# A patch tokenizer with its operands as pairs of 2-byte floats under a power of two per token tile

## What was changed

The patches and the token weights become f16 pairs. The weights get one power of two, from their peak, like the other weights: the maximum is taken on VectorE in the preparation, and the splits of the token weights move behind the scales. The patches get a power of two for each tile of 128 tokens. VectorE takes the largest magnitude of each partition of a tile (`patch_peaks`), a matmul with a matrix of ones sums those over the partitions, which bounds the peak and puts the sum in all partitions (`patch_bounds`, placed behind query tile 2 of the step before), and VectorE makes the two powers of two out of the exponent bits in six operations that each wait for the one before (`patch_scales`). ScalarE and VectorE apply the scale as they split, and the addition of the bias multiplies by its inverse. The bound is written into spare columns of the bank of the content scores.

```diff
@@
 PIECE = -(-DC * D // PIECES)
-QKV, OUT, GATE, FOLD, ATTN, BETA = range(6)
+TOK, QKV, OUT, GATE, FOLD, ATTN, BETA = range(7)
 PEAKS, POWERS = BETA + 1, ATTN + 1
@@
                 act.activation(out_turned[:, c, :], out_ps[:, c % 2, :], ACT.Copy).then_inc(out_turns, 1)
-            act.wait_ge(tok_in, 16)
+            act.wait_ge(scaling, 12)
             for c in range(KC):
-                act.activation(sb["tok_hi"][:, c, :], tok_raw[:, c, :], ACT.Copy).then_inc(his, 1)
-            act.wait_ge(scaling, 12)
+                act.activation(sb["tok_hi"][:, c, :], tok_raw[:, c, :], ACT.Copy, scale=sb["up"][:, TOK:TOK + 1].bitcast(F32)).then_inc(his, 1)
             for c in range(DC):
@@
             magnitude(row_peak[:, QKV:QKV + 1], gamma_peak[:])
-            for c in range(KC):
-                dve.wait_ge(his, c + 1)
-                dve.tensor_sub(sb["tok_lo"][:, c, :], tok_raw[:, c, :], sb["tok_hi"][:, c, :].bitcast(F32)).then_inc(los, 1)
+            dve.wait_ge(tok_in, 16)
+            magnitude(row_peak[:, TOK:TOK + 1], tok_raw[:].rearrange("p c n -> p (c n)"))
             dve.wait_ge(gap_mm, 1)
@@
             dve.wait_ge(scaling, 12)
+            for c in range(KC):
+                dve.wait_ge(his, c + 1)
+                dve.scalar_tensor_tensor(out=sb["tok_lo"][:, c, :], in0=tok_raw[:, c, :], scalar=sb["up"][:, TOK:TOK + 1].bitcast(F32),
+                                         in1=sb["tok_hi"][:, c, :], op0=ALU.mult, op1=ALU.subtract).then_inc(los, 1)
             for c in range(DC):
@@
-            pe.wait_ge(peaked, 7)
+            pe.wait_ge(peaked, 8)
             pe.transpose(peak_ps[0:PEAKS, 0, 0:P], row_peak[:], sb["ident"][:]).then_inc(peaks_mm, 1)
@@
         x_raw = sb["x_raw"]
-        x_hi = buf("x_hi", [P, TPG, KC * P], F32R)
-        x_lo = buf("x_lo", [P, TPG, KC * P], F32R)
+        x_hi = buf("x_hi", [P, TPG, KC * P], F16)
+        x_lo = buf("x_lo", [P, TPG, KC * P], F16)
+        x_peaks = buf("x_peaks", [P, TPG])
+        x_bound = buf("x_bound", [P, TPG])
+        x_exponent = buf("x_exponent", [P, 2, TPG], I32)
+        x_scale = buf("x_scale", [P, 2, TPG])
+        h_scale = buf("h_scale", [P, TPG])
         h = buf("h", [P, TPG, D])
@@
+        X_STEPS = 6
+        bound_ps = ac_ps[:, 0, GTOK + TPG * IMAGES:GTOK + TPG * IMAGES + TPG]
         qkv_down, gate_down = (sb["down"][:, k:k + 1].bitcast(F32) for k in (QKV, GATE))
@@
+            def patch_bounds(g):
+                hold_until(pe, [(s["x_peaked"], TPG * g + TPG)], pe_passed)
+                pe.matmul(bound_ps, sb["ones"][:], x_peaks[:], start=True, stop=True).then_inc(s["x_bound_mm"], 1)
@@
-            def position_scores(g, bank):
+            def position_scores(g, bank, last):
                 if bank == 0:
-                    hold_until(pe, [(s["qk_ready"], 2 * DC * g + DC),
-                                    (s["logits_read"], g)], pe_passed)
+                    hold_until(pe, [(s["qk_ready"], 2 * DC * g + DC), (s["logits_read"], g),
+                                    (s["x_scaling"], X_STEPS * g + X_STEPS + 1)][:2 if last else 3], pe_passed)
                 for t in range(TPG):
@@
                     query_key(i, e)
-                position_scores(i, 0)
-                position_scores(i, 1)
+                    if not last and e == 2:
+                        patch_bounds(i + 1)
+                position_scores(i, 0, last)
+                position_scores(i, 1, last)
                 query_key(i, DC + 1)
@@
+            patch_bounds(0)
             tokenize(0, True, (0, 1, 2))
@@
             def patches_hi(g, t):
-                act.wait_ge(x_loaded[t], 16 * g + 16)
+                if t == 0:
+                    act.wait_ge(s["x_scaling"], X_STEPS * g + X_STEPS - 1)
                 wait(act, s["tok_mm"], TPG * g - TPG + t + 1)
-                act.activation(x_hi[:, t, :], x_raw[:, t, :], ACT.Copy).then_inc(s["x_his"], 1)
+                act.activation(x_hi[:, t, :], x_raw[:, t, :], ACT.Copy, scale=x_scale[:, 0, t:t + 1]).then_inc(s["x_his"], 1)
@@
+            def patch_peaks(g):
+                for t in range(TPG):
+                    dve.wait_ge(x_loaded[t], 16 * g + 16)
+                    dve.tensor_reduce(x_peaks[:, t:t + 1], x_raw[:, t, :], axis=AX.X, op=ALU.max, apply_absolute_value=True
+                                      ).then_inc(s["x_peaked"], 1)
+            def patch_scales(g):
+                done = X_STEPS * g
+                dve.wait_ge(s["x_bound_mm"], g + 1)
+                dve.tensor_copy(x_bound[:], bound_ps).then_inc(s["x_scaling"], 1)
+                hold_until(dve, [(s["x_scaling"], done + 1)], dve_passed)
+                dve.tensor_scalar(x_exponent[:, 0, :], x_bound[:].bitcast(I32), 23, None, ALU.arith_shift_right).then_inc(s["x_scaling"], 1)
+                hold_until(dve, [(s["x_scaling"], done + 2)], dve_passed)
+                dve.tensor_scalar(x_exponent[:, 1, :], x_exponent[:, 0, :], LEAST_EXPONENT, -23, ALU.max, ALU.add).then_inc(s["x_scaling"], 1)
+                hold_until(dve, [(s["x_scaling"], done + 3)], dve_passed)
+                dve.tensor_scalar(x_exponent[:, 0, :], x_exponent[:, 1, :], -1, 245, ALU.mult, ALU.add).then_inc(s["x_scaling"], 1)
+                hold_until(dve, [(s["x_scaling"], done + 4)], dve_passed)
+                dve.tensor_scalar(x_scale[:].bitcast(I32), x_exponent[:], 23, None, ALU.logical_shift_left).then_inc(s["x_scaling"], 1)
+                hold_until(dve, [(s["x_scaling"], done + 5)], dve_passed)
+                dve.scalar_tensor_tensor(out=h_scale[:], in0=x_scale[:, 1, :], scalar=ROW_SCALE * ROW_SCALE,
+                                         in1=sb["down"][:, TOK:TOK + 1].bitcast(F32).broadcast_to([P, TPG]), op0=ALU.mult, op1=ALU.mult
+                                         ).then_inc(s["x_scaling"], 1)
...
                 dve.wait_ge(s["x_his"], TPG * g + t + 1)
-                dve.tensor_sub(x_lo[:, t, :], x_raw[:, t, :], x_hi[:, t, :].bitcast(F32)).then_inc(s["x_los"], 1)
+                dve.scalar_tensor_tensor(out=x_lo[:, t, :], in0=x_raw[:, t, :], scalar=x_scale[:, 0, t:t + 1], in1=x_hi[:, t, :],
+                                         op0=ALU.mult, op1=ALU.subtract).then_inc(s["x_los"], 1)
@@
                     wait(dve, s["resid_ready"], TPG * g)
-                dve.tensor_add(h[:, t, :], wide_ps[:, (t + 1) % 2, :], sb["tok_b"][:]).then_inc(s["h_ready"], 1)
+                dve.scalar_tensor_tensor(out=h[:, t, :], in0=wide_ps[:, (t + 1) % 2, :], scalar=h_scale[:, t:t + 1], in1=sb["tok_b"][:],
+                                         op0=ALU.mult, op1=ALU.add).then_inc(s["h_ready"], 1)
                 dve.wait_ge(s["h_ready"], TPG * g + t + 1)
@@
                 piece_peak(i)
+                if not last:
+                    patch_peaks(i + 1)
+                    patch_scales(i + 1)
                 if not last:
@@
             dve.memset(resets[:, :, 0:1], 0.0)
+            patch_peaks(0)
+            patch_scales(0)
             for t in range(TPG):
@@
                 chunks = KC if name == "tok" else DC
-                hold(first, f"{name}_hi", [P, chunks, cols // chunks], F32R if name == "tok" else F16)
-                hold(first, f"{name}_lo", [P, chunks, cols // chunks], F32R if name == "tok" else F16)
+                hold(first, f"{name}_hi", [P, chunks, cols // chunks], F16)
+                hold(first, f"{name}_lo", [P, chunks, cols // chunks], F16)
             hold(first, "ones", [P, P])
```

More of the change, by code:

```diff
@@ L392, in tower @@
         x_loaded = sb["x_loaded"]
-        names = """x_his x_los tok_mm h_ready stats_ready coef_work coef_ready u_ready resid_ready uT_mm w_his w_los
+        names = """x_peaked x_bound_mm x_scaling x_his x_los tok_mm h_ready stats_ready coef_work coef_ready u_ready resid_ready uT_mm w_his w_los
             qk_mm qk_ready bd_mm bd_ready bd_stored bd_shifted v_mm v_ready ac_mm sum_ready max_ready centred exped
```

## The computation

```python
h = einsum('bsk,ek->bse', patches(x), tok_w) + tok_b        # k = 768, e = 512
w = layernorm(h)
wn = layernorm(w) * gamma + beta                            # inside the attention
q, k, v = split(einsum('ibd,ed->ibe', wn, Wqkv))            # 8 heads of 64
score = einsum(q + r_w_bias, k) + rel_shift(einsum(q + r_r_bias, r_k))
h = h + w + einsum('ibe,de->ibd', softmax(score / 8) @ v, Wo)
xf = layernorm(h)
route = argmax(softmax(xf @ switch_w.T + switch_b))         # 16 experts, capacity 1.2 N / 16
h = h + where(kept, xf @ expert_w[route].T + expert_b, xf) * route_prob
```

## Where the time went without the edit

| what | number |
|---|---|
| median time | 3230.47 us |
| profiled execution | 3234.36 us, span 3232.5 us |
| granted TensorE clock, mean | 0.989 of full speed |
| TensorE busy | 3117.9 us (96%) |
| VectorE, ScalarE, GpSimd busy | 62%, 38%, 32% |
| tokenizer's matmuls, f32, 128x512 | 3 x 864, 413, 396 and 396 ns |
| output projection's matmuls, f16, 128x512 | 3 x 576, 380, 379 and 379 ns |
| split of one patch tile on VectorE | 972 ns, x144 |
| six f32 transposes of 128x128 in the tower | 0.88 us |
| small integer operations of VectorE in the preparation | 0.17 us, started 0.20 us apart |
| TensorE's first wait for a split patch tile | 10.3 us, once |

### One profiled run, no edit

How to read it: one execution, slowest core, us unless ns; L and a number is a source line. 1 busy time by engine, 2 the same in 40 slices (tenths; PEclk the granted TensorE clock), 3 DMA queues, 4 the chain that set the end, 5 groups by cost and what they waited for, 6 DMA issues and landing times. The chain is left out here.

```text
span 3232.5 us, 75912 instructions
## 1 busy us (share of the span) xinstructions
PE 3117.9 (96%) x29424; PEld 1954.9 (60%) x29424; DVE 1994.5 (62%) x3469; ACT 1229.7 (38%) x1915; POOL 1048.3 (32%) x1874
## 2 busy tenths in 40 slices
PE   4999999999999999999999999999999948999998
PEld 4666666666666666666666666666666634555554
DVE  4465656556565656565656565565656576777776
ACT  2434343434444443434343434344444442222221
POOL 1122222222222222232222222222222225777776
PEclk9999999999999999999999999999999979999999
DMA  4122131313131322222231313131313136257222
GB/s 165 64 83 106 68 116 68 106 68 106 68 106 68 106 74 100 82 91 93 81 107 67 116 68 106 68 106 68 106 69 105 61 124 207 61 158 255 69 63 68
DMA packets 148762, 312.55 MB, mean 97 GB/s; under 512 B 37772, under 2 KB 38412, under 8 KB 146160
## 3 DMA queue, kind: packets, MB, share of 16 engines
q1 hardware_dynamic: 109296, 259.40, 22.8%
q0 software_dynamic: 39424, 52.57, 5.1%
HBM read 219.17 MB, written 178.96 MB: 123 GB/s over the span
## 5 line engine op out<-in xcount | busy, mean ns | idle before, releaser
L422 PE MATMUL turn_ps<-wT_hi,qkv_hi_sb 128*128 128x384 f16 x1536 | 502.8, 327 | 3.6 <-DVE wT_lo L736 1.2
L423 PE MATMUL turn_ps<-wT_lo,qkv_hi_sb 128*128 128x384 f16 x1536 | 502.3, 327 | 0.0
L424 PE MATMUL turn_ps<-wT_hi,qkv_lo_sb 128*128 128x384 f16 x1536 | 501.7, 327 | 0.0
L422 PE MATMUL wide_ps<-tok_hi_sb,x_hi 128*128 128x512 f32 x864 | 357.0, 413 | 10.3 <-DVE x_lo L717 10.3
L717 DVE TENSOR_TENSOR x_lo<-x_raw_sb,x_hi 128x768 fp32r<-128x768 f32 x144 | 139.8, 972 | 345.8 <-ACT x_hi L599 345.8
L424 PE MATMUL wide_ps<-tok_hi_sb,x_lo 128*128 128x512 f32 x864 | 342.4, 396 | 0.0
L423 PE MATMUL wide_ps<-tok_lo_sb,x_hi 128*128 128x512 f32 x864 | 342.3, 396 | 0.0
L620 ACT ACTIVATE kT_sb<-turn_ps,qkv_b_sb,down_sb 64x384 f32<-64x384 f32 x384 | 256.2, 667 | 110.7 <-PE turn_ps L424 106.9
L956 POOL TENSOR_TENSOR kept<-coef,xf_sb 128x3 f32<-128x3 f32 x48 | 9.3, 193 | 851.6 <-DVE xf_sb L772 851.6
L1335 PE MATMUL prod<-w_hi_sb,xT_hi 128*128 128x512 f16 x704 | 267.6, 380 | 0.0
L1336 PE MATMUL prod<-w_lo_sb,xT_hi 128*128 128x512 f16 x704 | 267.6, 380 | 0.0
(11 more groups left out here) (220 smaller groups left out, 6091.6 us busy)
## 6 DMA issues: line engine op xcount, KB each, us to landing
x_raw_sb<-in_patches SPq DMA_DIRECT2D x144, 384.0 KB, 5.2
token_rows<-xf_sb SPq DMA_DIRECT2D x48, 774.0 KB, 5.9
token_rows<-resid_sb SPq DMA_DIRECT2D x48, 768.0 KB, 3.7
out_rows<-resid_sb SPq DMA_DIRECT2D x48, 768.0 KB, 4.0
shift_scratch<-bd SPq DMA_DIRECT2D x48, 384.0 KB, 2.3
bd<-shift_scratch SPq DMA_DIRECT2D x192, 96.0 KB, 2.1
piece<-in_expert_pieces SPq DMA_DIRECT2D x48, 341.5 KB, 3.2
w_raw_sb<-in_expert_wT SPq DMA_DIRECT2D x16, 1024.0 KB, 5.7
```

The lines of the kernel that those rows point to most:

```text
L422: pe.matmul(out, a_hi, b_hi, start=first, stop=False)
L423: pe.matmul(out, a_hi, b_lo, start=False, stop=False)
L424: return pe.matmul(out, a_lo, b_hi, start=False, stop=last)
```

## A guess before measuring

TensorE was taken to bound the part changed, streaming without gaps in the tower's groups. From 3230.5 us, less 44 for the types, plus 16 for the bound and 5 at the tower's start, came 3207.5; predicted 3207 us, range 3193 to 3224.

## Measured

The kernel now needs 1.3% less time.

The changed kernel takes 3189.93 us (3189.13 to 3192.3, four runs) against 3231.3 us before (3230.06 to 3232.66, four runs beside them). The ratio is 0.9873, with a 95% interval of 0.9861 to 0.9884: 41 us less, where 23 were forecast. The range began at 3193, so the time lies just outside it, on the faster side.

What follows compares the result with a forecast made beforehand.

Steps and rivals of the forecast that it cites:

- The direction: Whole kernel: faster by over 0.2%, chance 0.88; within 0.2%, 0.06; slower by over 0.2%, 0.06.
- the main term: Tokenizer matmuls on TensorE: 2-byte operands save 0.0173 us on each of 54 in 47 groups, 44 us, all on the path.
- The first group: First group of the tower: runs at half the clock, so its tokenizer matmuls gain nothing.
- the bound costs 0.25 us and 0.1 us of wait in each group, 16 us together: TensorE behind the third query tile: float32 matmul of three columns 0.25 us, wait for maxima 0.1 us; 0.35 x 47 = 16 us.
- the guess: The bound's float32 matmul between 2-byte ones: 0.25 us with its switch, estimated from six float32 transposes taking 0.88 us.
- The start of the tower: Before the tower's first split: maxima (2.9), bound (0.6) and chain (1.2) come ahead, 5 us later, nearly all on the path.
- the preparation: Token weights' split moves behind the scales; VectorE and ScalarE were idle before it, so nothing was counted.
- That part of the argument: VectorE in each group: free from 986.63, maxima end near 989.5, just before TensorE wants them at 989.6; later work keeps its place.
- its limit: Strongest opposing case: late maxima stop TensorE about 1 us a group; bound costs 1.3 us, 61 us in all, giving 3252 us.

## Afterwards

### Why the kernel was faster, and by more than predicted

The cause of the measured outcome: the tokenizer's 54 matmuls of a group start 0.2160 us apart with 2-byte operands and 0.2332 us apart with 4-byte ones, and TensorE, 96% busy, sets the pace. With only the types put back to 4 bytes and all the rest of the change kept, the kernel took 3241.22 us against 3189.93. From the first query matmul to the end of the tower these two differed by 49.0 us.

- The direction and the main term were right. The prediction took 0.0173 us for each of 54 x 47 matmuls, 44 us, from the starts of the kernel before. The trace after shows the same step. The Trainium skill, page "TensorE: Matmul & The Clock Gate", section "Back-to-back issue gap", gives columns / 2.4 + 2.5 ns as the gap of an isolated matmul at the full clock. That is 215.8 ns at 512 columns and 162.5 at 384; the traces agree for 2-byte operands, with 215.9 and 162.6 ns, and differ for 4-byte ones, with 233.2 and 174.7. The first group was said to gain nothing, at half the clock. It did gain: before, the distance between starts dropped below 0.43 us at 64.35 us, 5.3 us into its tokens, and after, at 64.91, 2.5 us into them. From the first token to the first query matmul the changed kernel spends 22.1 us for 24.1. Six matmuls fewer ran at half the clock, at 0.427 instead of 0.233 us, which makes 1.2 of these 2 us, an estimate: that part comes of when the clock rose, and only the rest is the type.
- The step that failed: "the bound costs 0.25 us and 0.1 us of wait in each group, 16 us together". It costs about 0.05 us a group, 2 to 3 us together. The stretch that holds it, the five query and key tiles, grew from 9.94 to 9.99 us. With the scale fixed and no bound a group took 51.82 us instead of 51.87, and with 4-byte pairs and the bound kept the tower took 2.0 us more than before. Three things went otherwise. The wait was zero: the three maxima took 2.66 us together, not 2.85, and were there 0.38 us early. At its own place the matmul costs 0.14 us and not 0.25, as the next one starts 0.14 us behind it; the guess set out from six float32 transposes that take 0.88 us, 0.15 us each, and put about 0.1 us on top for the switch between types, which did not show. And 0.08 us come back at the head of the group, where the second query matmul starts 0.17 us behind the first in the three kernels that have the bound, and 0.25 to 0.27 in the three that don't; why stays open. The step accounts for some 14 of the 22 us by which the spans fell more than forecast (44.9 against 23; the medians, 41.4).
- The start of the tower: 5 us were forecast and 1.2 came (first query matmul at 84.44 for 83.20). The maxima, the bound and the chain do delay the first split, by 5.5 us from the opening of the tower. But the preparation ended 2.3 us earlier, although it was counted as nothing. Its scales no longer stand behind the token weights' split: they were ready at 38.3 us instead of 44.1, and the split that now follows them gave 3.6 of these 5.8 us back. The other 2 us came from the shorter first tokens.
- A gain nobody counted: tile 2 of the tokens, behind the float32 matmuls of the attention, became 0.41 us shorter where the columns explain 0.31. That is 0.1 us, 5 us in all, and it lies in the first step behind the float32 matmuls (0.33 us before, 0.22 after). It goes back with the types, since the run with 4-byte pairs shows 4.31 us for the tile as before; which part of a switch from float32 to 4-byte pairs it is was not tried.
- VectorE's 186 us more of work cost nothing because it fell into a gap of 6.61 us a group. That part of the argument held, and so did its limit: with the bound placed one query tile (1.95 us) earlier TensorE stood 1.92 us a group and the kernel took 3275.86 us.
- In spans: 3232.5, less 49.0 for the types, and 2.0 more for the bound with its chain and the scaled additions and 1.2 at the start of the tower, is 3186.7, against 3187.6 measured; the experts' part took 0.9 us more. These are differences of the same traces, so the sum closes by itself; what tests it is the group. There 0.63 us of columns and 0.41 in tile 2, less 0.05 for the bound and 0.02 elsewhere, make the measured 0.97, 46 us in 47 groups. Another 1.2 us fell in the last step of the tower, 50.2 us for 51.5, which takes no tokens and so owes nothing to the types; its cause stays open. With 4-byte pairs that step took 51.4 us, so 1.1 of the 49.0 us are not the types' either, and that the 49 us expected of them were met to a tenth is in part luck.

### What to carry to other kernels

Where TensorE streams without gaps, read the price of a type from the distance between starts, and that of a small matmul from the starts on both sides of it and from the length of the whole group, not from other float32 matmuls: three float32 columns slipped in between 2-byte matmuls cost 0.14 us at their place and 0.05 us in the group, where 0.35 had been allowed. Work for another engine is free as long as it ends before TensorE's own order comes to it, so compare both times within one group, and place the consumer behind the first tile at which it holds; one tile earlier cost 86 us. Count the wake-up too: a matmul that stood for VectorE started 0.15 us behind its end. The next saving on these matmuls will be worth less, as the margin of the probabilities behind the tokens is down from 1.37 to 0.76 us, and with a quarter of the columns gone from most of them 49 of 124 us were lost, most of them to that wait and to the one of the output projection behind it (0.39 us a group each).

### What the runs showed of the hardware

- 4-byte pairs stream 2.19 columns in a nanosecond at the full clock, at 512 and at 384 columns, and 2-byte ones 2.40. At half the clock both start 0.427 us apart with 512 columns, so the wider type costs nothing there. The starts of the first group in the kernel before, and in the changed one, in TensorE's timelines:

```profile
59.65 0.63 PE L423 MATMUL wide_ps<-tok_lo_sb,x_hi 128*128 128x512 f32 x1
60.08 0.63 PE L424 MATMUL wide_ps<-tok_hi_sb,x_lo 128*128 128x512 f32 x1
60.51 0.63 PE L422 MATMUL wide_ps<-tok_hi_sb,x_hi 128*128 128x512 f32 x1
```

```profile
62.78 0.63 PE L432 MATMUL wide_ps<-tok_lo_sb,x_hi 128*128 128x512 f16 x1
63.21 0.63 PE L433 MATMUL wide_ps<-tok_hi_sb,x_lo 128*128 128x512 f16 x1
63.63 0.63 PE L431 MATMUL wide_ps<-tok_hi_sb,x_hi 128*128 128x512 f16 x1
```

- The load of the next weights does not have to fit between two starts. It is shown as 0.19 us for 4-byte weights, and with 384 columns the matmuls started 0.1747 us apart all the same.
